# Attention with relative position terms: high query rows loaded ahead of the third block's output store, relative terms filled four at a time over two banks

### Which function is being tuned?

```python
qkv = x @ qkv_w + qkv_b                      # x is layer-normed, S = 48*48 = 2304 tokens, C = 384
q, k, v = ...                                # 12 heads of 32
attn  = einsum('bqd,bkd->bqk', q * scale, k)
rel_h = einsum('bhwc,hkc->bhwk', qr, Rh)     # 48 terms per query, from its row of the image
rel_w = einsum('bhwc,wkc->bhwk', qr, Rw)     # 48 terms per query, from its column
attn  = softmax(attn + rel_h[..., :, None] + rel_w[..., None, :])
x = x + (attn @ v) @ proj_w + proj_b
x = x + mixture_of_experts(layernorm(x))     # 8 experts, the best 2 of each token
```

### What does the change do?

In `phase_rel` a fill holds four columns or rows instead of two. Each has 192 of 256 places, so a fill lies over two PSUM banks, and there are four such rings instead of eight single banks; the 96 columns and rows of a group take 24 fills instead of 48. In `phase_attention` the loads of the high rows of head h+2 (`load_hi`) are issued ahead of the store of head h's third block, as soon as head h's scores are done, instead of behind that store and the third block's low rows, three score units later.

```diff
-        CPB = 2
-        BANKS = 8
+        CPB = 4
+        RINGS = 4
+        WIDE = 256
...
-        ps = ctx.enter_context(nc.psum_tensor("ps", [P, BANKS, 512], F32))
+        ps = ctx.enter_context(nc.psum_tensor("ps", [P, RINGS, CPB, WIDE], F32))
...
-                        last = pe.matmul(ps[0:SIDE, bank, n * NQ:(n + 1) * NQ],
+                        last = pe.matmul(ps[0:SIDE, ring, n, 0:NQ],
                                          tab[:, a, SIDE - 1 - c:REL - c], q_sb[g % 2][:, :, own], start=True, stop=True)
...
-            v = ps[0:SIDE, f % BANKS, 0:CPB * NQ].rearrange("r (c h y) -> r c h y", c=CPB, h=HPT)
+            v = ps[0:SIDE, f % RINGS, :, 0:NQ].rearrange("r c (h y) -> r c h y", h=HPT)
...
                 for b in range(QBLOCKS):
 
+                    if b == QBLOCKS - 1 and h < HEADS - 2:
+                        sp.wait_ge(s_ok, UNITS * (h + 1))
+                        load_hi(h + 2, par)
                     store(h, par, b)
                     sp.wait_ge(s_ok, UNITS * h + TILES * (b + 1))
                     load_rest(h + 1, b)
                     if b < 2:
                         load_max(h + 1, b)
-                if h < HEADS - 2:
-                    sp.wait_ge(s_ok, UNITS * (h + 1) + LEAD)
-                    load_hi(h + 2, par)
                 load_max(h + 1, 2)
```

More of the change, by code:

```diff
@@ L435, in _ @@
                     sp.wait_ge(r_hi, FILLS * g + made)
-                    sp.wait_ge(r_lo, BANKS + FILLS * g + made)
+                    sp.wait_ge(r_lo, RINGS + FILLS * g + made)
                     for h in range(HPT):
@@ L470, in _ @@
                 for f in range(FILLS):
-                    a, bank = ORDER[f // (FILLS // 2)], f % BANKS
+                    a, ring = ORDER[f // (FILLS // 2)], f % RINGS
                     if a == 1 and f * CPB % (SIDE // Q_PARTS) == 0:
@@ L510, in _ @@
         def _(dve):
-            dve.sem_inc(r_lo, BANKS)
+            dve.sem_inc(r_lo, RINGS)
             dve.wait_ge(mask_ok, 2)
```

### What did one profiled run look like?

The page is one execution under the profiler, slowest core; times in us unless marked ns, Lnnn a source line. Parts: engine busy times, 40 slices in busy tenths (PEclk is TensorE's granted clock), DMA queues, the critical chain, the costliest instruction groups (busy, mean ns, idle before and its releaser), DMA issues. The chain is left out here.

```text
span 2269.8 us, 34244 instructions
## 1 busy us (share of the span) xinstructions
PE 2056.3 (91%) x11132; PEld 1801.0 (79%) x11132; DVE 1423.4 (63%) x2321; ACT 1481.7 (65%) x2533; POOL 919.2 (40%) x621
## 2 busy tenths in 40 slices
PE   6965589999999999999999999674799999999997
PEld 6932278888888888888888888462688888989997
DVE  5665679898998998989899996377333443110000
ACT  3354078888888888888888889412355555555554
POOL 0061323333333333333333334480555666555553
PEclk9955689999999999999999999787699999999999
DMA  6699933665546455563565534422433443211111
GB/s 215 220 253 271 182 84 69 117 112 104 108 73 133 87 111 94 106 131 71 110 113 107 113 66 99 129 101 73 160 85 105 140 125 99 49 37 29 29 29 15
DMA packets 92822, 247.02 MB, mean 109 GB/s; under 512 B 10168, under 2 KB 44440, under 8 KB 88420
## 3 DMA queue, kind: packets, MB, share of 16 engines
q1 hardware_dynamic: 81024, 223.57, 40.9%
q0 software_dynamic: 10672, 20.46, 5.4%
q10 hardware_dynamic: 960, 0.80, 0.1%
HBM read 179.27 MB, written 65.52 MB: 108 GB/s over the span
## 5 line engine op out<-in xcount | busy, mean ns | idle before, releaser
L896 DVE TENSOR_REDUCE mx<-ps_m 128x1 f32<-128x384 f32 x1212 | 643.7, 553 | 109.6 <-PE ps_m L751 104.3
L608 POOL TENSOR_TENSOR p_lo<-p_f,p_hi 128x768 fp32r<-128x768 f32 x216 | 398.1, 1843 | 767.8 <-ACT p_f L855 767.8
L849 ACT ACTIVATE p_hi<-ps_s 128x768 fp32r<-128x768 f32 x648 | 528.5, 816 | 147.2 <-PE ps_s L765 143.6
L855 ACT ACTIVATE p_f<-ps_s 128x768 f32<-128x768 f32 x648 | 525.7, 811 | 0.0
L751 PE MATMUL ps_m<-key_hi,query_hi 128*128 128x384 f32 x1240 | 419.4, 345 | 44.5 <-DMA query_hi<-rel_hi_d 35.7
L608 DVE TENSOR_TENSOR p_lo<-p_f,p_hi 128x768 fp32r<-128x768 f32 x432 | 414.2, 959 | 37.5 <-ACT p_f L855 36.4
L762 PE MATMUL ps_s<-query_hi,key_hi 128*128 128x384 f32 x1296 | 338.2, 342 | 10.4 <-DMA query_rest<-m_d 8.3
L775 PE MATMUL ps_o<-p_hi,val 128*65 128x384 f32 x1296 | 331.3, 337 | 1.7 <-POOL p_lo L608 1.7
L765 PE MATMUL ps_s<-query_rest,key_rest 121*128 121x384 f32 x1296 | 331.8, 337 | 0.0
L775 PE MATMUL ps_o<-p_lo,val 128*65 128x384 f32 x1296 | 331.5, 337 | 0.0
L751 PEld LDWEIGHTS ps_m<-key_hi,query_hi 128*128 128x128 f32 x1240 | 232.5, 189 | 89.0 <-DMA query_hi<-rel_hi_d 39.3
(11 more groups left out here) (247 smaller groups left out, 2242.5 us busy)
## 6 DMA issues: line engine op xcount, KB each, us to landing
query_rest<-rel_lo_d SPq DMA_DIRECT2D x36, 864.0 KB
query_rest<-qk_lo_d SPq DMA_DIRECT2D x36, 576.0 KB
query_rest<-qk_hi_d SPq DMA_DIRECT2D x36, 576.0 KB
query_hi<-rel_hi_d SPq DMA_DIRECT2D x12, 864.0 KB, 19.3
w_raw__19867<-w_u SPq DMA_DIRECT2D x12, 768.0 KB, 5.8
w_raw__19868<-w_u SPq DMA_DIRECT2D x12, 768.0 KB, 4.3
w_raw__19869<-w_u SPq DMA_DIRECT2D x12, 768.0 KB, 4.5
w_raw__19870<-w_u SPq DMA_DIRECT2D x12, 768.0 KB, 4.4
```

The lines of the kernel that those rows point to most:

```text
L608: engine.tensor_tensor(p_lo[r][:], p_f[idx % 2], p_hi[r][:].bitcast(F32), ALU.subtract).then_inc(lo_done(0, idx)[0], 1)
L849: act.activation(p_hi[r][:], ps_s[:, bank:bank + 2, 0:TB], ACT.Exp).then_inc(hi_ok, 1)
L855: act.activation(p_f[idx % 2], ps_s[:, bank:bank + 2, 0:TB], ACT.Exp).then_inc(f_ok, 1)
L896: dve.tensor_reduce(mx[s // TILES][:, s // 3 % 6, col:col + 1], ps_m[:, c, 0:TB], AX.X, ALU.max).then_inc(mx_ok, 1)
```

### How fast was the old version?

| What | Before |
| --- | --- |
| Time, median of 3 runs | 2270.21 us (2269.88 to 2273.95) |
| Profiled execution, its own time | 2271.55 us |
| Its span | 2269.8 us |
| TensorE busy | 2056.3 us (91%) |
| ScalarE busy | 1481.7 us (65%) |
| VectorE busy | 1423.4 us (63%) |
| GpSimd busy | 919.2 us (40%) |
| Relative terms: first to last subtraction | 132.6 to 215.9 us |
| Attention: first to last matmul of the maxima | 243.3 to 1383.4 us |

### What did the forecast say?

VectorE was taken as busiest in the relative-term stage, which partly follows the DMA queue, and TensorE as the limit in attention. 2270.2 - 5 (wider fills) - 5 (moved load) = 2260 us, 8 times in 10 between 2253 and 2267.

### Did it help?

The kernel needs nearly the same time, 0.49% less.

| What | Before | After |
| --- | --- | --- |
| Time, median | 2270.21 us (5 runs, 2268.81 to 2273.95) | 2259.60 us (5 runs, 2258.27 to 2264.75) |
| Ratio to before | | 0.9951, 95% interval 0.9935 to 0.9967 |
| Profiled execution, its own time | 2271.55 us | 2264.75 us |
| Its span | 2269.8 us | 2263.0 us |
| First subtraction of the relative stage to the end of the last | 132.65 to 216.48 us | 133.87 to 215.60 us |

The kernel is 10.6 us faster by the medians. The profiled execution after is the slowest of its five, so its span shows less of the gain. Read by stretch, the two spans differ like this: up to the first scores matmul the kernel after is 2.1 us later, from the first to the last scores matmul it needs 1142.5 us instead of 1150.9 (8.4 us less), and behind that 830.3 instead of 830.8 us. The 2.1 us are 0.8 us at the first matmul of the maxima and 1.3 us behind it.

A forecast was written before the change was run, and what follows sets the result against it.

The forecast's parts named there:

- The halves: Relative-term stage with wider fills, and attention with the high query rows loaded sooner: 5 us less claimed for each.
- That term: Attention: TensorE's maxima for the next head no longer wait for the high query rows, about 5 us less.
- The step that missed: Attention: the maxima's wait for the high query rows was taken as 5.8 us over nine heads.
- The first step that missed: Relative-term stage: VectorE's subtractions need 72 x 0.959 = 69.0 us instead of 78.0, 9.0 us less.
- The second step that missed: Relative-term stage: of VectorE's 9.0 us saving, 5 us in all was to survive in the kernel's time.
- the last group's saving: Relative-term stage, last group of heads: its 3.0 us lie straight before the final stores and count in full.
- a third of the rest: Relative-term stage, first two groups: a third of their 6.0 us survives, waits for landed stores give the rest back.
- The feared way to a slower kernel: Attention: third store queues behind query and key rows, TensorE waits 1.5 us per head; about 2280 us, slower 0.05.

### Why was the prediction right in its total and wrong in its parts?

**The total and the direction were right.** 2260 us was forecast with a gain in two halves of 5 us, one from each part of the change; 2259.60 us was measured, against 2270.21 us before. The halves were wrong: the moved load brings 8 to 9 us and the wide fills about 1 us. That the total fits so well is luck: two errors of about 4 us with opposite signs cancelled.

**The main cause is the moved load of the high query rows.** These are the high parts of the queries and relative terms, which TensorE needs for the row maxima of the next head. With their load moved and the fills left as they were, the kernel ran at 0.9961 of the kernel before (0.9948 to 0.9974), about 8.9 us of the whole change's 0.0049 x 2270 = 11.1 us. TensorE sets the pace in attention, and before the change its matmuls for these maxima stood still for the rows in each of ten heads. The rows landed 19.3 us after their issue (median), behind the low rows of the third query block. Issued some 7 us earlier in their head and ahead of those, they land in 9.0 us, and no such wait is left. From the first to the last scores matmul attention shrank from 1150.9 to 1142.5 us. Every trace with the moved load shows 1142.5 to 1143.0 us there, with either fill width and with any part of the stores left out; the two without it show 1150.9 and 1153.2 us. The clock has no part in this: between 400 and 1380 us the granted clock is 1.00, the level of 2.4 GHz, before and after. Whether the earlier issue or the place ahead of the low rows would do alone was not tried. By their sizes, 7 and 10 us against a longest wait of 1.7 us, either should be enough, but no run shows it.

**That term was under-sized: 5 us forecast, 8.4 us measured.** The step that missed took the wait from the row of the matmuls, 5.8 us over nine heads. The row of the weight loads ahead of the same matmuls says 9.0 us in ten heads. The second head, in which the rows first came late, shows why the matmuls' row falls short. This is TensorE's timeline before the change (start us, us, what):

```profile
411.44 0.52 PE L762 MATMUL ps_s<-query_hi,key_hi 128*128 128x384 f32 x2
411.80 0.51 PE L765 MATMUL ps_s<-query_rest,key_rest 121*128 121x384 f32 x2
...
413.21 0.51 PE L762 MATMUL ps_s<-query_hi,key_hi 128*128 128x384 f32 x2
413.56 0.51 PE L765 MATMUL ps_s<-query_rest,key_rest 121*128 121x384 f32 x2
414.20 0.44 PE L751 MATMUL ps_m<-key_hi,query_hi 128*128 128x384 f32 x1
...
415.36 0.51 PE L762 MATMUL ps_s<-query_hi,key_hi 128*128 128x384 f32 x2
```

One unit took 413.21 - 411.44 = 1.77 us and the next one, in which the rows were missing, 415.36 - 413.21 = 2.15 us, 0.38 us more. The row of the matmuls counts no wait in this head, that of the weight loads 0.5 us. The Trainium skill, in "Perfetto Trace Analysis", section "Tensor Engine Instruction (MATMUL, LD_WEIGHTS)", says that the end of a TensorE instruction is estimated from its size and not observed. This trace agrees: the pair that starts at 411.44 is drawn to 411.96 us, 0.16 us past the start of its successor at 411.80, and part of a wait hides in such overlap.

**The wide fills were over-sized twice: 5 us forecast, 0.9 us measured** (ratio 0.9996, 0.9987 to 1.0005, with the wide fills alone). A fill is what TensorE puts into PSUM before ScalarE and VectorE read it in the relative-term stage; the change doubles it, so VectorE subtracts 72 times over 768 elements instead of 144 times over 384.

The first step that missed is the saving itself. The forecast multiplied the mean duration by the count, 144 x 0.542 = 78.0 against 72 x 0.959 = 69.0 us, 9.0 us less. But durations of neighbours overlap. With 24 subtractions in 11.24 us one starts every 0.465 us, with 12 of the double size in 10.45 us one every 0.864 us: 144 x 0.465 = 67.0 and 72 x 0.864 = 62.2 us, 4.8 us less. With the stores of the first two of the three groups of heads left out (and the moved load in both kernels), the stage ran without a gap and took just that, 67.0 us with the narrow and 62.3 us with the wide fills. The kernel took 2247.81 and 2242.52 us, 5.3 us apart, in four runs each whose ranges overlap by 0.3 us. The Trainium skill, "Perfetto Trace Analysis", section "Optimizing Scalar/DVE Operations", says that the write-acknowledgement half of an instruction's fixed cost overlaps with the next instruction; the 77 ns between duration and pitch (542 and 465) agree. The same section of the Trainium skill gives about 125 ns of fixed cost for VectorE on PSUM, by which 72 instructions fewer would save an estimated 9.0 us. The runs here decide for 2 x 0.465 - 0.864 = 0.066 us, which is 4.8 us.

The second step that missed is how much survives. The forecast saw VectorE as busy for 78 of about 83 us, let the last group's saving through whole, and a third of the rest. VectorE really works in 67 of 83.8 us. In each of the three groups of heads it fills two output buffers one after the other, and at four of these six starts it waits for ScalarE, which copies first and may do so only when the buffer's former stores have landed: 24.8 us of such waits of ScalarE before, 22.5 us after. The windows of the kernel after show that it is the DMA that stays busy instead (us, then the five engines' busy time, granted clock, DMA share, GB/s):

```profile
130.00:150.00 20.00, 16.52 (x87) 12.71 (x88) 16.13 (x19) 15.29 (x21) 17.15 (x9) 0.50 1.05 274
150.00:170.00 20.00, 15.80 (x76) 10.15 (x74) 15.21 (x18) 11.95 (x16) 16.76 (x14) 0.50 0.89 278
170.00:190.00 20.00, 10.28 (x48) 6.66 (x48) 10.46 (x12) 9.11 (x12) 8.35 (x4) 0.50 1.02 325
190.00:210.00 20.00, 14.07 (x67) 9.27 (x68) 15.32 (x18) 14.61 (x20) 0.00 (x0) 0.50 0.84 247
210.00:230.00 20.00, 3.07 (x15) 1.82 (x13) 5.59 (x7) 3.61 (x5) 0.00 (x0) 0.50 0.85 244
```

The DMA share is 0.84 or more in each of these stretches, while VectorE works for 10.46 of 20 us between 170 and 190. With half of the stores left out (those of the low parts) attention began 11.1 us sooner, its first matmul at 232.2 instead of 243.3 us, the load moved in both. About half of that is the stage itself, 75.2 instead of 80.9 us. Doubling the fill brought attention forward by nothing, with all stores (243.3 us with narrow fills, 243.2 and 244.1 with wide ones) and with half of them (232.2 and 232.3). The share alone does not say what about the stores sets the pace: from 130 to 210 us it is 0.97 at 286 GB/s with all stores and still 0.85 at 193 GB/s with half of them. Bytes, number of stores and their order in the queue were not told apart. The last subtraction does end 0.9 us earlier after the change (216.48 and 215.60 us). But the stage is only 2.1 us shorter (83.8 and 81.7 us), less than the 2.9 us between two traces with narrow fills (83.8 us, and 80.9 us with the moved load alone), and the first matmul of attention does not follow it. Where the last group's saving is lost stays open.

**The feared way to a slower kernel did not come.** The store behind the query rows was to hold up GpSimd's accumulating store and its low parts. It would have made TensorE wait some 1.5 us in each of ten heads. TensorE's wait for those parts over the whole kernel is 1.6 us after and 1.7 us before, and the store is issued 2.7 us behind the last load of the high rows, as soon as its block is done.

### What carries over to other kernels?

Price an instruction that is repeated back to back by its pitch, the length of a run divided by its count, and not by its mean duration: here that halves the worth of merging pairs. For a wait of TensorE read the row of the weight loads beside that of the matmuls (9.0 and 5.8 us here, where the stretch shrank by 8.4 us), or compare the length of a unit with and without the wait. And where an engine restarts each time that a buffer's store has landed, ask first what the stores allow: here 4.8 us less work on VectorE gave 0.9 us, with an interval that holds zero, while issuing one load sooner and ahead of others gave 8.9 us.

### What did the runs show of the hardware that was not expected?

- VectorE's subtraction of 48x384 lasts 542 ns in the trace and one starts every 465 ns; of 48x768 it lasts 942 ns, one every 864 ns. 384 more elements cost 399 ns. If the first 384 cost the same, a fixed 66 ns is left for each instruction, which is an estimate from two sizes. The wide one reads a rectangle over two PSUM banks with gaps of 64 places, and it is no longer than the subtraction of 768 elements of the low parts in attention (959 ns).
- ScalarE overlaps in the same way: 24 copies of 48x384, each at least 470 ns long, took 9.14 us, one every 0.38 us. It has more room in the stage than its durations say.
- The same kernel spreads by some us from run to run: 2267.83 to 2275.21 us over 17 runs of the kernel before. A gain of 1 us, as that of the wide fills, was not resolved with 12 runs.
- The way of the first maxima through HBM at the start of attention can be one source of this spread: TensorE waits 6.1 to 11.3 us for them in the eight traces, with either fill width (8.3, 8.3, 9.9 and 9.2 us with the narrow, 6.3, 10.0, 11.3 and 6.1 us with the wide).
